# Attention with experts: ones-products moved behind later fills, gate and up products divided inside a chunk, first group re-ordered

### What does this kernel compute?

```python
xn = layernorm(x)
# attention, 16 heads of 32
q, k, v = proj(xn, Wq), proj(xn, Wk), proj(xn, Wv)
q, k = rope(q), rope(k)
scores = where(causal, -inf, q @ k.T / sqrt(32))
attn_out = (softmax(scores) @ v) @ Wo.T
# experts (64, at most 64 rows each), x_ec = rows routed to the expert
g = silu(einsum('ech,ehi->eci', x_ec, w_gate))
u = einsum('ech,ehi->eci', x_ec, w_up)
y = einsum('eci,eih->ech', g * u, w_down)          # weighted, scatter-added
shared = (silu(xn[0] @ w_sh_gate) * (xn[0] @ w_sh_up)) @ w_sh_down   # likewise for each sequence
out = x + attn_out + combined(y) + shared
```

### What does the change do?

The ones-product of key tile 0 stays behind `values`; that of tiles 1 and 3 goes behind the first transposed fill, that of tile 2 behind the second fill of scores. The gate and up products, eight parts (chunk, gate or up) of a pair, are placed 3, 3 and 2 around the fills instead of 4, 2 and 2; in the first pass of a sequence 5 and 3 instead of 4, 2 and, one pass later, 2. In that first pass the expert's rows are transposed ahead of the V projection of tile 2 (and copied by ScalarE before it), and the V projection of tile 3 moves ahead of the first transposed fill. The tanh of the first pair moves to the end of the first pass.

```diff
--- before.py
+++ after.py
@@ -961,6 +961,7 @@
                     expert_tanh(0, 0)
                     expert_turned(0, 0)
                 expert_out(0)
+                expert_rows(i, 1)
                 value(2)
                 act.wait_ge(added, FIRST + 16 * ADDS * i)
                 for g in range(NG + 1):
@@ -969,21 +970,19 @@
                         act.wait_ge(shift_full, START + NG * i + g)
                         nc.scalar.activation(shift_rows[:], sum_bank[:], ACT.Copy).then_inc(shift_in, 1)
                         if g == 1:
-                            expert_tanh(i, g)
+                            value(3)
                         exps(g - 1, 0)
-                        if g == 1:
-                            value(3)
                         if pair:
                             expert_turned(i, g)
                     if 0 < g < NG:
                         expert_out(g)
-                    if g < NG and (g + 1 < PAIRS or more):
+                    if 0 < g < NG and (g + 1 < PAIRS or more):
                         expert_rows(i, g + 1)
                     if g:
                         exps(g - 1, 1)
                         exps(g - 1, 2)
-                        if g < NG and (g + 1 < PAIRS or more):
-                            expert_tanh(i, g + 1)
+                    if g < NG and (g + 1 < PAIRS or more):
+                        expert_tanh(i, g + 1)
                     if g >= 2:
                         heads_out(g - 2)
                 heads_out(NG - 1)
@@ -1142,18 +1141,21 @@
                     last = nc.tensor.transpose(ea[:, k * P:(k + 1) * P], xe[:, k * P:(k + 1) * P], ident[:])
                 last.then_inc(xeT_full, 1)
 
-            def expert_gate_up(i, g, chunks=range(KC)):
-                if chunks[0] == 0:
+            GATE_UP = [(k, w) for k in range(KC) for w in range(2)]
+
+            def expert_gate_up(i, g, parts=GATE_UP):
+                if parts[0] == (0, 0):
                     pe.wait_ge(xeT_ready, START + PAIRS * i + g + 1)
                     pe.wait_ge(ye_ready, START + PAIRS * i + g)
-                for k in chunks:
-                    pe.wait_ge(gu_in[k], START + 32 * (PAIRS * i + g + 1))
-                    for w, b in ((0, ea), (1, eb)):
-                        for ab in range(2):
-                            last = nc.tensor.matmul(b[ab * CAP:(ab + 1) * CAP, 0:I],
-                                                    xeT[:, k, ab * CAP:(ab + 1) * CAP], wgu[:, w, ab, k],
-                                                    start=(k == 0), stop=(k == KC - 1), skip_group_check=True)
-                    last.then_inc(gu_full, 1)
+                for k, w in parts:
+                    if w == 0 or (k, w) == parts[0]:
+                        pe.wait_ge(gu_in[k], START + 32 * (PAIRS * i + g + 1))
+                    for ab in range(2):
+                        last = nc.tensor.matmul((ea, eb)[w][ab * CAP:(ab + 1) * CAP, 0:I],
+                                                xeT[:, k, ab * CAP:(ab + 1) * CAP], wgu[:, w, ab, k],
+                                                start=(k == 0), stop=(k == KC - 1), skip_group_check=True)
+                    if w:
+                        last.then_inc(gu_full, 1)
 
             def expert_turn(i, g):
                 pe.wait_ge(he_ready, START + PAIRS * i + g + 1)
@@ -1222,7 +1224,7 @@
 
                 def heads(g, out, left, tiles):
 
-                    pe.wait_ge(masked, START + NT * (NG * i + g) + {0: 1, 1: 3, 2: 4}[tiles[-1] if tiles[-1] != 3 else 1])
+                    pe.wait_ge(masked, START + NT * (NG * i + g) + {0: 1, 1: 3, 3: 3, 2: 4}[tiles[-1]])
                     for t in tiles:
                         for h in range(GH):
                             last = nc.tensor.matmul(out[h * HD:(h + 1) * HD, t * P:S], left(t, h),
@@ -1242,6 +1244,7 @@
                 def sums(g, tiles):
 
                     if tiles[0] == 0:
+                        pe.wait_ge(v_ready, START + NT * (i + 1))
                         pe.wait_ge(shift_in, START + NG * i + min(g + 2, NG))
                         if g == NG - 1:
                             pe.wait_ge(o_inv, START + 2 * (NG * i + g))
@@ -1328,43 +1331,46 @@
                     if g < NG:
                         scores(g, 0)
                     if g == 0:
+                        expert_rows(i, 1)
                         project_v(2)
                     else:
                         shifts(g - 1)
                         if g >= 2:
                             values(g - 2, (0, 1, 3))
-                            sums(g - 2, (0, 1, 3))
+                            sums(g - 2, (0,))
                         else:
-                            expert_gate_up(i, 1, range(3, KC))
+                            project_v(3)
                         scores_t(g - 1, 0)
-                        if g == 1:
-                            project_v(3)
-                        else:
+                        if g >= 2:
+                            sums(g - 2, (1, 3))
                             values(g - 2, (2,))
-                            sums(g - 2, (2,))
                         if pair:
                             expert_turn(i, g)
                     if g < NG:
                         scores(g, 1)
+                        if g >= 2:
+                            sums(g - 2, (2,))
                         if g:
                             expert_down(g)
-                    if next_pair:
+                    elif g >= 2:
+                        sums(g - 2, (2,))
+                    if g and next_pair:
                         expert_rows(i, g + 1)
                     if g:
                         scores_t(g - 1, 1)
                     if next_pair:
-                        expert_gate_up(i, g + 1, range(2))
+                        expert_gate_up(i, g + 1, GATE_UP[:3] if g else GATE_UP[:5])
                     if g == NG:
                         pe.wait_ge(o_lo, START + NG * i + 2)
                         output(0, range(2))
                     if g < NG:
                         scores(g, 2)
                     if next_pair:
-                        expert_gate_up(i, g + 1, range(2, 3))
+                        expert_gate_up(i, g + 1, GATE_UP[3:6] if g else GATE_UP[5:])
                     if g:
                         scores_t(g - 1, 2)
                         if next_pair:
-                            expert_gate_up(i, g + 1, range(3, KC))
+                            expert_gate_up(i, g + 1, GATE_UP[6:])
                 if more:
                     turn_x(i + 1, 0)
                 output(1, range(2))
```

### What did one profiled run look like?

How to read it: one execution, slowest core, us unless ns; L and a number is a source line. 1 busy time by engine, 2 the same in 40 slices (tenths; PEclk the granted TensorE clock), 3 DMA queues, 4 the chain that set the end, 5 groups by cost and what they waited for, 6 DMA issues and landing times.

```text
span 1447.4 us, 24855 instructions
## 1 busy us (share of the span) xinstructions
PE 1326.4 (92%) x10584; PEld 862.5 (60%) x10584; DVE 872.1 (60%) x1405; ACT 408.2 (28%) x549; POOL 381.8 (26%) x448
## 2 busy tenths in 40 slices
PE   5999999798999999989998999999999999999975
PEld 5888888574447545754574457445744674466433
DVE  4878788554546555656465646564747475647452
ACT  2222122112332233223322332233233223332331
POOL 0366555531320132022202220231123112211221
PEclk9999999899999999999999999999999999999988
DMA  6233333157826472656266616761676166822611
GB/s 198 88 117 118 132 104 116 48 161 248 274 66 190 147 246 59 189 182 215 56 189 212 218 23 190 236 201 20 187 244 194 49 169 231 276 76 65 220 36 29
DMA packets 141566, 217.91 MB, mean 151 GB/s; under 512 B 21184, under 2 KB 88256, under 8 KB 141424
## 3 DMA queue, kind: packets, MB, share of 16 engines
q1 hardware_dynamic: 125344, 190.71, 38.0%
q0 software_dynamic: 16112, 25.61, 10.0%
HBM read 182.59 MB, written 33.98 MB: 150 GB/s over the span
## 4 chain that ended last, share of the span: by engine, by line
PE 54%; DVE 16%; ACT 6%; issue 1%; POOL 1%; DMA 1%; ACTq 0%; DVEq 0%; SPq 0%; POOLq 0%
PE ring L1271 12%; DVE peak L1064 9%; PE ring L1203 6%; PE ring L1188 6%; ACT prob L930 5%; PE ea L1153 5%; DVE ring L1059 4%; PE sum_bank L1228 4%; PE o_bank L1228 4%; PE eb L1153 4%; PE ring L1305 3%; PE o_bank L55 3%; PE ring L1174 2%; DVE t L1082 2%; PE eb L1259 2%; PE ring L1207 2%
## 5 line engine op out<-in xcount | busy, mean ns | idle before, releaser
L1059 DVE TENSOR_TENSOR ring<-ring,mask 128x512 f32<-128x512 f32 (+1 forms) x96 | 84.2, 877 | 257.2 <-PE ring L1188 257.2
L930 ACT ACTIVATE prob<-ring 128x2048 f32<-128x2048 f32 (+1 forms) x96 | 153.0, 1594 | 260.1 <-PE ring L1207 260.1
L1064 DVE TENSOR_REDUCE peak<-ring 128x4 f32<-128x2048 f32 (+3 forms) x128 | 187.8, 1488 | 3.3
L867 POOL TENSOR_SCALAR_AFFINE_SELECT prob<-prob 128x512 f32<-128x512 f32 x128 | 79.6, 633 | 414.1 <-ACT prob L930 414.1
L1082 DVE RECIPROCAL t<-sum_bank 128x256 f32<-128x256 f32 x64 | 109.9, 1738 | 86.6 <-PE sum_bank L1228 86.6
L76 POOL DMA_INDIRECT slots<-entry,row_u x128 | 139.7, 1091 | 37.4 <-issue 37.4
L1271 PE MATMUL ring<-w_h,xT_h 128*128 128x512 f32 x288 | 119.7, 416 | 8.1 <-SPq L784 8.1
L1153 PE MATMUL ea<-wgu,xeT 128*64 128x384 f32 x512 | 109.1, 505 | 6.7 <-ACT xeT L900 6.7
L857 POOL DMA_INDIRECT out_rows<-ye,now_s x64 | 92.5, 1446 | 84.7 <-DMA out_rows<-ye,now_s 74.4
L1271 PE MATMUL ring<-w_h,xT_l 128*128 128x512 f32 x288 | 114.1, 396 | 0.0
L1271 PE MATMUL ring<-w_l,xT_h 128*128 128x512 f32 x288 | 113.0, 392 | 0.0
(11 more groups left out here) (189 smaller groups left out, 2622.3 us busy)
## 6 DMA issues: line engine op xcount, KB each, us to landing
wgu<-in_w_gate SPq DMA_DIRECT2D x128, 384.0 KB, 5.1
wgu<-in_w_up SPq DMA_DIRECT2D x128, 384.0 KB, 6.5
wdn<-in_w_down SPq DMA_DIRECT2D x64, 768.0 KB, 6.1
x_in<-in_x SPq DMA_DIRECT2D x8, 1024.0 KB, 5.8
xn_rows<-xn SPq DMA_DIRECT2D x8, 1024.0 KB
out_rows<-y_out SPq DMA_DIRECT2D x32, 256.0 KB, 2.2
out_rows<-prob POOLq DMA_DIRECT2D x8, 1024.0 KB, 13.7
x_rows<-xn_rows SPq DMA_DIRECT2D x7, 1024.0 KB, 5.9
```

What stands on the lines that cost most here:

```text
L930: nc.scalar.activation(prob[:, :, to:to + width], ring[:, :, 0:width], ACT.Exp, scale=SCALE)\
L1059: nc.vector.tensor_tensor(diagonal, diagonal, mask[:, 0:own * P].unsqueeze(1).to_broadcast([P, GH, own * P]), ALU.add)\
L1064: nc.vector.tensor_reduce(peak[:, t], ring[:, :, col:col + width], AX_X, ALU.max)\
```

### How fast was the old version?

| What | Value |
| --- | --- |
| Time, median of 3 | 1448.88 us |
| Profiled execution: time, span | 1449.2 us, 1447.4 us |
| TensorE matmuls busy | 1326.4 us, 92% of the span |
| VectorE busy | 872.1 us, 60% |
| ScalarE busy | 408.2 us, 28% |
| GpSimd busy | 381.8 us, 26% |
| Mean granted TensorE clock | 0.987 |
| Chain that ended last | PE 54%, DVE 16%, ACT 6% |

### What did the forecast say?

The prediction took TensorE to bound each sequence, with only its waits to win: 0.8 + 0.5 + 0.9 + 0.9 + 0.5 = 3.6 us for each of eight sequences, 28 us with the last's missing part; 1421 us, range 1411 to 1434 us.

### What happened to the run time?

Run time went down by 2.5%.

| | Before | After |
| --- | --- | --- |
| Median, us | 1448.89 (4 runs) | 1412.03 (1409.95 to 1412.51, 4 runs) |
| Ratio, 95% interval | | 0.9745 [0.9728, 0.9762] |
| Profiled execution: time, span, us | 1449.2, 1447.4 | 1412.51, 1410.7 |
| TensorE busy, us | 1326.4 | 1330.4 |
| Mean granted TensorE clock | 0.987 | 0.982 |

The account below looks back on a forecast made before the run.

Parts of the forecast that it names:

- The main cause: Between two projection stages: TensorE waits some 8.5 us per sequence, mostly at the four ring banks; only these waits can be won.
- The strongest rival: Chain of peaks and exponentials sets the period; freed gaps return, uncovered 1.6 us remains: 13 us slower, 1462 us; slower 0.04.
- 3.6 us was forecast: Each of eight sequences: 0.8 first group, 0.5 group 1, 0.9 each groups 2 and 3, 0.5 group 4.
- 0.5 us of the wait at the third transposed fill: Gate/up in three parts instead of four: third score fill comes forward, saving about 0.5 us of the next peak wait.
- the forecast's 0.9 us in passes 2 and 3: Groups 2 and 3: estimated gain of 0.9 us each, from the moved ones-products and the gate/up parts.
- 0.3 us for a wait on the peaks at the first transposed fill: Ones-product ahead of transposed scores: exponential starts earlier until VectorE's peaks limit, roughly 0.3 us of the 0.86 lost.
- pass 4: Group 4, whose exponential waits total 0.9 us: estimated gain 0.5 us.
- the stall that the first pass uncovers: First group: V projection no longer hides the 1.89 us exponential; about 1.6 us reappears ahead of the next score fill.
- 0.7 us of the wait for the expert's rows: First group: the 0.7 us wait for the expert rows is lost.
- 1.2 us of the first transposed fill's wait: First group: a 1.2 us wait goes, because the V projection now fills it.
- its 0.8 us: First group: net gain about 0.8 us after the two waits won and the exponential that reappears.

### Why was the prediction right, and where its sizes were off?

In a pass of the loop over g TensorE fills the ring, four PSUM banks, three times with scores, whose row peaks VectorE takes, and three times with transposed scores, whose exponentials ScalarE takes. The forecast was 1421 us with a range of 1411 to 1434 us, 28 us gained; with 1412.03 us the kernel gained 36.9 us and lies at the lower edge of the range. The main cause is the one it named: TensorE waited at the four ring banks for VectorE's peaks and ScalarE's exponentials, and the change puts work that had no such wait into these gaps. TensorE's waits over the span before (total us, times, longest):

```profile
PE ring L1203 <- DVE peak L1064: 36.4, 56, 2.1
...
PE ring L1188 <- ACT prob L930: 10.0, 17, 2.0
...
PE ring L1203 <- ACT prob L930: 7.9, 16, 1.0
PE ring L1188 <- DVE peak L1064: 6.9, 16, 0.6
PE ea L1153 <- ACT xeT L900: 6.7, 9, 0.7
```

and after:

```profile
PE ring L1190 <- ACT prob L930: 14.0, 9, 2.0
...
PE ring L1205 <- DVE peak L1063: 5.5, 10, 2.1
...
PE ring L1205 <- ACT prob L930: 3.2, 8, 0.4
PE ring L1190 <- DVE peak L1063: 2.8, 8, 0.4
...
PE ea L1154 <- ACT xeT L900: 0.7, 1, 0.7
```

The transposed fills' waits on the peaks fell from 36.4 to 5.5 us, their waits on the exponentials from 7.9 to 3.2 us, the score fills' waits on the peaks from 6.9 to 2.8 us, and the wait for the expert's rows from 6.7 to 0.7 us; the score fills' waits on the exponentials rose from 10.0 to 14.0 us. TensorE's idle time fell by 40.7 us, the span by 36.7 us. No arithmetic was saved.

**The parts add up.** The strongest rival said that the ring is one chain of peaks and exponentials, so that a freed gap returns at the next fill. It does not: with the ones-products moved alone the kernel gained 12.4 us, with the gate and up products divided alone 15.4 us, and with the first pass re-ordered alone 8.5 us, 36.3 us together against 36.9 us for all three, each to some 2.5 us either way. The traces say it more sharply. From the transposes of the peaks in pass 1 of one sequence to those of the next, the median of seven distances is:

| Kernel | Distance, us | Shorter by |
| --- | --- | --- |
| before | 141.40 | |
| ones-products moved alone | 139.45 | 1.95 |
| gate and up products divided alone | 139.50 | 1.90 |
| first pass re-ordered alone | 140.00 | 1.40 |
| all three | 136.07 | 5.33 |

The three parts sum to 5.25 us. With the ones-products moved alone the waits of 0.6 us at the third transposed fill stayed as they were.

**What was off is the size of most terms.** An undisturbed sequence gained 5.3 us where 3.6 us was forecast. For the division of the gate and up products in a pass the forecast took 0.5 us of the wait at the third transposed fill, which was 0.62 us before. Nothing of it was left: alone the division took away 23 waits and gained 15.4 us, 0.67 us for each of 23 passes, where 11.5 us was forecast; in its trace the passes are 0.62 to 0.65 us shorter. For the ones-products the forecast's 0.9 us in passes 2 and 3 leaves 0.4 us without the division; alone they made each of these passes 0.79 us shorter. It had held back 0.3 us for a wait on the peaks at the first transposed fill. In fourteen of the sixteen passes there is no such wait; in the other two it is 0.25 us, and one of these is pass 2 of the sequence shown. There VectorE's mask begins 1.45 us after the score fill in either kernel, and 1.1 us in the sequence before it; why is open. Right in size were pass 4, 0.46 us where 0.5 us was forecast, and the stall that the first pass uncovers, 1.5 us where 1.6 us was forecast.

**The first pass was mis-sized, 0.8 us against 1.40 us in an undisturbed sequence.** The V projection that moved ahead of the first transposed fill did uncover the exponential, as forecast. But the terms that the forecast names, 0.7 us of the wait for the expert's rows and 1.2 us of the first transposed fill's wait, less the 1.6 us stall, give 0.3 us and not its 0.8 us. The runs showed waits that it did not name: 0.62 us ahead of the next pass's first score fill and 0.23 us ahead of the second score fill went, and 0.35 us ahead of the third came. So the waits from the first score fill to the second transposed fill fell from 3.19 to 2.26 us, 0.93 us; that 0.8 us is near this is luck. And the sum counted waits alone: the stretch became 1.40 us shorter, and the other 0.47 us is work that takes less time behind its new neighbours. The four transposes of the peaks show part of it. TensorE's timeline before, where gate and up products (128x64 weights) follow:

```profile
771.78 0.66 PE L1219 MATMUL sum_bank<-ident,shift 128*128 128x128 f32 x4
772.37 0.87 PE L1153 MATMUL ea<-wgu,xeT 128*64 128x384 f32 x4
```

and after, where the V projection (128x128 weights) follows:

```profile
757.84 0.66 PE L1221 MATMUL sum_bank<-ident,shift 128*128 128x128 f32 x4
758.25 0.48 PE L55 MATMUL o_bank<-w_h,xT_h 128*128 128x512 f32 x1
```

From the start of the transposes to the next product it is 0.59 us before and 0.41 us after. The Trainium skill, in "TensorEngine Tiling (Array Packing)", section Key Properties, says that a change of tiling mode drains TensorE; these rows agree, with 0.18 us for one such change. Where the rest of the 0.47 us lies was not taken apart.

**What was given back.** Eight undisturbed sequences would have gained some 42 us; the kernel gained 36.9 us. The forecast saw the uncovered exponential but not that the clock can fall behind it. In two sequences of the profiled execution the down product behind the 1.5 us stall took 3.69 and 4.49 us instead of 2.80 us, at a granted clock of 0.59 to 0.92 in the stretches there, and pass 1 took 21.53 and 21.64 us instead of 20.4 us. With six products whose result is not used in the stall, no down product at that place was long, and the kernel took 1409.33 us against 1412.7 us on the same chip. In the two traces of that kernel pass 1 takes 20.42 to 20.45 us in all 16 sequences; in two traces of the whole change it is 1.1 to 1.2 us longer in 5 of 16. So the stall's price in a pass is shown. The intervals of the two times, 0.9720 to 0.9747 and 0.9741 to 0.9771 of the time before, still overlap a little, so that it costs the whole 3 us is likely and not settled.

That the time lies in the range at all owes something to this loss, which the forecast did not have: with the stall filled the kernel took 1409.33 us, below the 1411 us where the range begins. This is luck.

Two more losses stand in the profiled execution. The down products together rose from 89.5 to 93.5 us; 2.6 us of that are the two above, and 1.5 us are that of the first expert, before

```profile
331.94 2.80 PE L1259 MATMUL eb<-wdn,heT 128*64 128x512 f32 x12 [0.58 <-ACT heT L909]
```

and after:

```profile
331.70 4.28 PE L1262 MATMUL eb<-wdn,heT 128*64 128x512 f32 x12 [0.58 <-ACT heT L909]
```

It is long in the seven traces other than that of before, those of the ones-products and of the division alone among them, so it is no price of the new stall; how often it is long in the kernel before is not known. And from the transposes of pass 4 of the last sequence to the end it is 46.0 us after and 45.0 us before; the granted clock after was 0.74 from 1380 to 1385 us there. In the trace of the first pass re-ordered alone, one long down product (0.9 us) and that of the first expert (1.5 us) make up most of what is missing between its 8.5 us and eight times 1.40 us, 11.2 us, if its other executions were like it.

### What carries over to other kernels?

Where several engines pass a few banks around, list each wait of the busiest engine in one period with its releaser, and move work without that dependence to the spot just ahead of the wait; here the waits at different fills could be won one by one, and a wait that was covered with enough work left nothing. Cut a long block at a place that matches the moment when the banks come free, as three parts instead of four did here. Look at what a moved block used to cover: here it left a 1.5 us stall, behind which the clock sometimes fell. And read several periods of a trace, not one: here the sequence looked at was one of two with a wait of 0.25 us that the others do not have.

### What did the runs show of the hardware?

A stall of 1.5 us in an otherwise busy TensorE was followed by a lower granted clock in some sequences and not in others. In three traces of kernels that have this stall, 6 of 24 sequences show a down product of 3.67 to 4.49 us behind it (2.80 us elsewhere), at a granted clock down to 0.57 in a stretch of 4 us, which lies near the lower of the two levels, 1.2 of 2.4 GHz. In five traces of kernels without the stall (before, the two parts without the first pass, the filled one twice) none of 40 sequences does at that place. The stalls of 0.4 to 1.2 us in the sequences had no such effect in the trace of before, where the clock stayed at 1.00 from 300 to 1375 us in every stretch of 25 us.

One other stall of this size stands in every kernel: 1.84 us ahead of the turn of the first expert of the first sequence. Behind it the down product took 4.19 to 4.49 us in seven of the eight traces, and 2.80 us in that of before. So a stall of 1.5 to 1.8 us was followed by the lower clock often, but not each time.

The Trainium skill, in "TensorE: Matmul & The Clock Gate", section "A second HAM failure mode: psum-queue depth-cycling", tells of short idles between groups of matmuls, frequent enough to make the clock swing between its levels. The long down products agree that a short idle can be followed by the lower level; here it was a single stall, and in a quarter of the sequences.
